# Mixture-of-experts blocks with swapped operands and a staging copy, and other carriers for weights and zeros

### Which function is being tuned?

```python
buf = jnp.zeros((E, C, D)).at[sorted_eid, pos].set(x[tok], mode='drop')   # E=32, C=512, D=256
gu  = jnp.einsum('ech,ehf->ecf', buf, w13)                                # f = 256
g, u = jnp.split(gu, 2, axis=-1)
act = jax.nn.silu(g) * u
eo  = jnp.einsum('eci,eih->ech', act, w2)
```

### What does the change do?

Blocks end without GpSimd's drain (`no_gpsimd_drain=True`). The zeros for `slots_in` go in 17 transfers of half the size, in steps 1 to 3 of attention A in place of 0 to 2, and the loads of `w13` one step later. Attention B's weights are loaded by GpSimd. In the experts the gate and up weights of a block are copied by VectorE, from an address in a register, into one of three staging buffers; these are now stationary and the rows move, in eight instructions of 128 columns, so that silu(g)*u comes out transposed. The transpose of the activations and its copy are gone. All laps are written out, without a loop; registers are loaded 8 at a time into two sets, on SyncE, TensorE and VectorE.

```diff
-CLEAR_BLOCKS = 16
+CLEAR_BLOCKS = 8
...
-        block = ctx.enter_context(nc.Block())
+        block = ctx.enter_context(nc.Block(no_gpsimd_drain=True))
...
-                if 3 <= t <= 6 and v == 3:
-                    e = (t - 3) * 8
+                if 4 <= t <= 7 and v == 3:
+                    e = (t - 4) * 8
...
-                if 0 <= t <= 2 and v in (1, 9, 17):
-                    clear_slots(act, g, zeros, t * 3 + v // 8)
+                n = (t - 1) * 6 + v // 4
+                if 1 <= t <= 3 and v % 4 == 3 and n < CLEARS:
+                    clear_slots(act, g, zeros, n)
...
-    eng.load(registers, table[0:1, bass.ds(lap * RING, TABLE_PAD + RING)])
-    return [eng.snap(r, min_val=0, max_val=largest) for r in registers]
+    eng.load(registers[lap % 2], table[0:1, TABLE_PAD + lap * RING:TABLE_PAD + (lap + 1) * RING])
+    return [eng.snap(r, min_val=0, max_val=largest) for r in registers[lap % 2]]
...
+    DEEP, STAGES, LAPS = 4, 3, BLOCKS // RING
...
+        stage = m.sb("stage", [P, STAGES, KD, 2 * INNER])
...
+            def gate_up(j):
                 pe.wait_ge(rows_t_ready, j + 1)
+                pe.wait_ge(staged, j + 1)
                 wait(pe, act_ready, j - 1)
-                for k in range(KD):
-                    last = nc.tensor.matmul(ps_g[:, s % 2, 0:2 * INNER], rows_t[:, s % 4, k],
-                                            g.w13[:, bass.ds(owner_of(s, 1), 1), k, :].rearrange("p o f -> p (o f)"), start=(k == 0), stop=(k == KD - 1))
+                for half in range(2):
+                    for k in range(KD):
+                        last = nc.tensor.matmul(ps_g[:, j % 2, half * P:(half + 1) * P],
+                                                stage[:, j % STAGES, k, half * INNER:(half + 1) * INNER],
+                                                rows_t[:, j % DEEP, k], start=(k == 0), stop=(k == KD - 1))
                 last.then_inc(gu_ready, 1)
...
-                nc.tensor.transpose(ps_o[:, s % 2, D:D + P], act[:, s % 4], ident).then_inc(act_turned, 1)
...
-            pipeline(pe, BLOCKS, [(0, turn), (1, gate_up), (2, turn_act), (3, down)], RING, next_owners)
+            for t in range(BLOCKS + 2):
+                if t < BLOCKS:
+                    turn(t)
+                    if t % RING == 0:
+                        owners[t // RING] = table_lap(pe, g.owner, registers, t // RING, E - 1)
+                if 0 <= t - 1 < BLOCKS:
+                    gate_up(t - 1)
+                if t >= 2:
+                    down(t - 2)
...
-                nc.scalar.copy(act_t[:, s % 4], ps_o[:, s % 2, D:D + P]).then_inc(act_t_ready, 1)
-
-            if load_next:
-                load_next(nc.scalar)
...
+        if load_next:
+            @block.gpsimd
+            def _(pool):
+                load_next(nc.gpsimd)
+                wait_next(pool)
...
+            def stage_weights(j, owner):
+                wait(dve, gu_ready, j - STAGES + 1)
+                nc.vector.tensor_copy(stage[:, j % STAGES].rearrange("p k f -> p (k f)"),
+                                      g.w13[:, bass.ds(owner, 1)].rearrange("p o k f -> p (o k f)")).then_inc(staged, 1)
...
+            for t in range(-1, BLOCKS + 2):
+                if t + 1 < BLOCKS:
+                    if (t + 1) % RING == 0:
+                        held = table_lap(dve, g.owner, registers, (t + 1) // RING, E - 1)
+                    stage_weights(t + 1, held[(t + 1) % RING])
+                if 0 <= t - 1 < BLOCKS:
+                    activate(t - 1)
+                if t >= 2:
+                    move_out(t - 2)
+                if 0 <= t < TILES + 3:
+                    relocate(t)
```

More of the change, by code:

```diff
@@ L108, in then @@
         self.eng.wait_ge(self.sem, self.i * self.per + self.k)
[L111 to L136, removed]
 class Memory:
@@ L1564, in _, with table_lap @@
             read(dve, ("D", B - 1))
-def load_table(eng, table, registers, lap, largest):
-    eng.load(registers, table[0:1, bass.ds(lap * RING, TABLE_PAD + RING)])
-    return [eng.snap(r, min_val=0, max_val=largest) for r in registers]
+def table_lap(eng, table, registers, lap, largest):
+    eng.load(registers[lap % 2], table[0:1, TABLE_PAD + lap * RING:TABLE_PAD + (lap + 1) * RING])
+    return [eng.snap(r, min_val=0, max_val=largest) for r in registers[lap % 2]]
 def ffn_experts(nc, g, tag, load_next, wait_next):
+    DEEP, STAGES, LAPS = 4, 3, BLOCKS // RING
     with ExitStack() as ctx:
         m = Memory(nc, ctx, tag + "_experts")
-        rows, rows_t = m.sb("rows", [P, RING, D]), m.sb("rows_t", [P, 4, KD, P])
-        silu = m.sb("silu", [P, 4, INNER])
-        act, act_t, res = m.sb("act", [P, 4, INNER]), m.sb("act_t", [P, 4, P]), m.sb("res", [P, RING, D])
+        rows, rows_t = m.sb("rows", [P, RING, D]), m.sb("rows_t", [P, DEEP, KD, P])
+        silu, act_t, res = m.sb("silu", [P, DEEP, P]), m.sb("act_t", [P, DEEP, P]), m.sb("res", [P, RING, D])
+        stage = m.sb("stage", [P, STAGES, KD, 2 * INNER])
         ps_t, ps_g, ps_o = m.ps("ps_t", [P, 2, 512]), m.ps("ps_g", [P, 2, 512]), m.ps("ps_o", [P, 2, 512])
@@ L1584, in ffn_experts @@
         turned, rows_t_ready, gu_ready = m.sem("turned"), m.sem("rows_t_ready"), m.sem("gu_ready")
-        silu_ready, act_ready, act_turned, act_t_ready = m.sem("silu_ready"), m.sem("act_ready"), m.sem("act_turned"), m.sem("act_t_ready")
+        silu_ready, act_ready = m.sem("silu_ready"), m.sem("act_ready")
+        staged = m.sem("staged")
         out_ready, res_ready = m.sem("out_ready"), m.sem("res_ready")
@@ L1589, in ffn_experts, with load @@
         ident = g.const("ident")
-        block = ctx.enter_context(nc.Block())
+        block = ctx.enter_context(nc.Block(no_gpsimd_drain=True))
         @block.sync
         def _(sp):
[L1594 to L1600, removed]
+            registers = [[sp.alloc_register(f"{tag}_place{n}_{r}") for r in range(RING)] for n in range(2)]
+            def load(j, place):
@@ L1601, in load, with store @@
                 wait(sp, turned, j - RING + 1)
-                sp.dma_start(rows[:, s], g.slots_in[bass.ds(place[TABLE_PAD + s] * P, P), :]).then_inc(loads[s], 16)
-            def store(j, s, lap):
+                sp.dma_start(rows[:, j % RING], g.slots_in[bass.ds(place * P, P), :]).then_inc(loads[j % RING], 16)
+            def store(j):
                 sp.wait_ge(res_ready, j + 1)
-                sp.dma_start(g.results[bass.ds(j * P, P), :], res[:, s]).then_inc(stores[s], 16)
-            pipeline(sp, BLOCKS, [(7, store), (0, load)], RING, next_places)
+                sp.dma_start(g.results[j * P:(j + 1) * P, :], res[:, j % RING]).then_inc(stores[j % RING], 16)
@@ L1609, in _ @@
+            for t in range(BLOCKS + RING - 1):
+                if t < BLOCKS:
+                    if t % RING == 0:
+                        places = table_lap(sp, g.place, registers, t // RING, E * CAP // P)
+                    load(t, places[t % RING])
+                if t >= RING - 1:
+                    store(t - RING + 1)
             for s in range(RING):
-                sp.wait_ge(stores[s], 16 * (BLOCKS // RING))
+                sp.wait_ge(stores[s], 16 * LAPS)
         @block.tensor
@@ L1613, in _ @@
         def _(pe):
[L1614 to L1624, removed]
+            registers = [[pe.alloc_register(f"{tag}_owner{n}_{r}") for r in range(RING)] for n in range(2)]
@@ L1625, in turn, with owner_of @@
+            owners = {}
+            def owner_of(j):
+                return owners[j // RING][j % RING]
+            def turn(j):
+                pe.wait_ge(loads[j % RING], 16 * (j // RING + 1))
                 wait(pe, rows_t_ready, j - 1)
                 for k in range(KD):
-                    last = nc.tensor.transpose(ps_t[:, s % 2, k * P:(k + 1) * P], rows[:, s, k * P:(k + 1) * P], ident)
+                    last = nc.tensor.transpose(ps_t[:, j % 2, k * P:(k + 1) * P], rows[:, j % RING, k * P:(k + 1) * P], ident)
@@ L1628, in turn @@
                 last.then_inc(turned, 1)
-            def gate_up(j, s, lap):
+            def gate_up(j):
                 pe.wait_ge(rows_t_ready, j + 1)
+                pe.wait_ge(staged, j + 1)
                 wait(pe, act_ready, j - 1)
-                for k in range(KD):
-                    last = nc.tensor.matmul(ps_g[:, s % 2, 0:2 * INNER], rows_t[:, s % 4, k],
-                                            g.w13[:, bass.ds(owner_of(s, 1), 1), k, :].rearrange("p o f -> p (o f)"), start=(k == 0), stop=(k == KD - 1))
+                for half in range(2):
[3 more added lines that the diff above has]
+                                                rows_t[:, j % DEEP, k], start=(k == 0), stop=(k == KD - 1))
@@ L1636, in gate_up, with down @@
                 last.then_inc(gu_ready, 1)
-            def turn_act(j, s, lap):
+            def down(j):
                 pe.wait_ge(act_ready, j + 1)
                 wait(pe, res_ready, j - 1)
```

(53 more changed lines are left out.)

### What does the profiler show before the change?

The page is one execution under the profiler, slowest core; times in us unless marked ns, Lnnn a source line. Parts: engine busy times, 40 slices in busy tenths (PEclk is TensorE's granted clock), DMA queues, the critical chain, the costliest instruction groups (busy, mean ns, idle before and its releaser), DMA issues. The chain is left out here.

```text
span 1439.6 us, 24183 instructions
## 1 busy us (share of the span) xinstructions
PE 1105.6 (77%) x6220; PEld 779.4 (54%) x6221; DVE 786.6 (55%) x2332; ACT 710.2 (49%) x2083; POOL 580.2 (40%) x709
## 2 busy tenths in 40 slices
PE   3577999998429989858989898888999359898300
PEld 2334555553227777635766666666777247777300
DVE  4455888873415333356677676776665344333333
ACT  3045777766214444336776767676677124444100
POOL 3023466667500000145555756665456310000376
PEclk8679999999659999969999999999999679999755
DMA  3766444522354444311001100110000234444344
GB/s 109 240 196 202 126 145 145 150 67 83 137 153 151 138 145 139 109 50 30 19 15 31 40 31 31 41 34 30 8 23 31 95 96 143 142 142 146 105 121 120
DMA packets 121039, 142.47 MB, mean 99 GB/s; under 512 B 14512, under 2 KB 110640, under 8 KB 119792
## 3 DMA queue, kind: packets, MB, share of 16 engines
q1 hardware_dynamic: 78192, 77.99, 18.3%
q0 software_dynamic: 12288, 33.57, 7.4%
q10 hardware_dynamic: 30464, 29.79, 6.5%
HBM read 76.02 MB, written 65.14 MB: 98 GB/s over the span
## 5 line engine op out<-in xcount | busy, mean ns | idle before, releaser
L1634 PE MATMUL f_experts_ps_g<-g_w,f_experts_rows_t 128*128 x768 | 203.4, 388 | 8.8 <-ACT f_experts_rows_t L1654 6.7
L1227 POOL TENSOR_SCALAR g_w<-g_w,b_share 128x256 f32<-128x256 f32 x128 | 137.8, 1076 | 119.7 <-DVE b_share L1495 117.3
L1677 DVE TENSOR_TENSOR f_experts_act<-f_experts_silu,f_experts_ps_g 128x128 f32<-128x128 f32 x192 | 55.3, 288 | 229.4 <-ACT f_experts_silu L1659 229.4
L974 DVE TENSOR_REDUCE a_row_max<-a_ps_m 128x2 bf16<-128x512 f32 (+1 forms) x192 | 129.6, 683 | 61.9 <-PE a_ps_m L747 60.5
L1220 POOL DMA_INDIRECT b_got<-results,g_slot_out x64 | 70.4, 1100 | 221.0 <-ACT b_weights_q_scale L1106 207.8
L1362 ACT ACTIVATE g_w<-b_ps_s,b_peak 128x256 f32<-128x256 f32 x256 | 119.5, 474 | 77.2 <-DVE b_peak L1502 76.9
L875 ACT ACTIVATE a_probs<-a_ps_s 128x512 f32<-128x512 f32 x192 | 113.9, 603 | 88.3 <-PE a_ps_s L715 87.9
L1728 POOL DMA_INDIRECT store_got<-results,g_slot_out x64 | 63.9, 999 | 212.1 <-PEq L1746 192.9
L1654 ACT COPY f_experts_rows_t<-f_experts_ps_t 128x256 f32<-128x256 f32 x192 | 71.4, 373 | 149.6 <-PE f_experts_ps_t L1627 115.6
L1634 PEld LDWEIGHTS f_experts_ps_g<-g_w,f_experts_rows_t 128*128 128x128 f32 x768 | 133.4, 194 | 21.7 <-issue 10.4
L1264 PE MATMUL b_ps_s<-b_k_t,b_weights_q_t 128*128 128x256 f32 x512 | 136.0, 389 | 1.2 <-ACT g_w L1362 1.2
(11 more groups left out here) (293 smaller groups left out, 2430.6 us busy)
## 6 DMA issues: line engine op xcount, KB each, us to landing
f_experts_rows<-slots_in SPq DMA_DIRECT2D x192, 128.0 KB, 2.1
results<-f_experts_res SPq DMA_DIRECT2D x192, 128.0 KB, 1.7
slots_in<-a_zeros ACTq DMA_DIRECT2D x8, 2048.0 KB, 8.7
g_w<-a_scratch SPq DMA_DIRECT2D x48, 192.0 KB
g_w<-in_w ACTq DMA_DIRECT2D x4, 2048.0 KB
g_w<-in_w SPq DMA_DIRECT2D x6, 1024.0 KB, 8.6
a_scratch<-a_parts_t SPq DMA_DIRECT2D x8, 512.0 KB, 3.2
a_k_t<-a_scratch SPq DMA_DIRECT2D x72, 32.0 KB
```

Source lines behind the costliest of these rows:

```text
L974: nc.vector.tensor_reduce(row_max[:, c, first:first + reps], ps_m[:, n % 2].rearrange("p (r s) -> p r s", s=(c + 1) * P), AX.X, ALU.max).t ...
L1227: nc.gpsimd.tensor_scalar(probs[:, n % PROBS, 0], probs[:, n % PROBS, 0], share[:, n % SMALL, 0:1], None, ALU.mult).then_inc(p_scaled, 1)
L1634: last = nc.tensor.matmul(ps_g[:, s % 2, 0:2 * INNER], rows_t[:, s % 4, k], g.w13[:, bass.ds(owner_of(s, 1), 1), k, :].rearrange("p o f -> ...
```

### How fast was the old version?

| what | value |
|---|---|
| time, median of 3 runs | 1433.69 us (1433.51 to 1436.54) |
| the profiled execution | 1441.33 us, span 1439.6 us |
| TensorE busy | 1105.6 us (77%) |
| VectorE busy | 786.6 us (55%) |
| ScalarE busy | 710.2 us (49%) |
| GpSimd busy | 580.2 us (40%) |
| gate-and-up products, L1634 | 768 instructions, 203.4 us busy, 388 ns each |
| first experts phase | first row load issued at 408.07 us, next block's first work at 606.27 us |
| second experts phase | last result store issued at 1348.0 us, first gather of the last block at 1350.9 us |

### Faster or slower?

Run time went down by 5.6%.

The changed kernel takes 1355.39 us (median of 4 runs, 1351.53 to 1357.02) against 1434.03 us before (median of 4, 1433.51 to 1436.54): the ratio is 0.944, with a 95% interval of 0.942 to 0.947, or 78.6 us by the medians. Executions of one kernel differ by 3 to 8 us, once by 13. The profiled one of after was the quickest of its four (1351.53 us, span 1349.8 us), that of before a long one (1441.33 us).

A forecast was written before the change was run, and what follows sets the result against it. TensorE was taken to bound the experts' blocks; start -10, period -21, laps -17, staging copy +11 and drains -3 summed to -40 us, so 1394 us, range 1370 to 1422.

The forecast's parts named there:

- the stall at the laps: Experts, TensorE's 1.4 us a lap of register loading: halved by 8 registers and no loop, 24 laps, -17 us.
- the staging copy: Experts, VectorE's copy of 512 columns, at most 0.84 us: 0.3 us a block in each phase's first 19 blocks, +11 us.
- the drains: Ends of blocks: leaving out GpSimd's drains saves some 3 us.
- the zeros: Attention A: moving the zeros from step 0 changes nothing, within 4 us.
- the period: Experts' steady stretch: without the activations' transpose a block takes 1.51 us, not 1.62; over 2 x 96 blocks -21 us.
- the start of the experts: First experts block: GpSimd issues attention B's weights instead of ScalarE, saving 10 of 16.3 us before the first copy.
- the strongest way to the other side: Experts: weight loads not hidden, 0.19 us a product, 192 blocks cost 115 us, about 1505 us; chance of slower 0.08.

### Why was the prediction wrong?

The direction was right, the gain only half: 40 us were forecast and 78.6 measured, so that the time, 1355.4 us, lies below the range. The main cause of the gain lies in the experts, and it is two parts of one size: the new lap scheme and the swapped operands, together 53 us of the 78.6. With the laps written out and 8 registers loaded in two sets, and nothing else changed, the kernel before went from 1435.4 to 1408.8 us, -26.6. With all of the change but the swap it took 1381.7 us, so the swap brings the other -26.3. Put back one at a time into the changed kernel, the drains cost 11.0 us, the weight loads on ScalarE 8.0 and the old zeros, with the loads of `w13`, 5.5. Together that is 77.4 us of the 78.6. Taken by the ratios to the kernel before, which came out 1 to 3 us longer in these runs, the last three are 9, 7 and 4 us, the first two 28 each, and the sum is 76.

Against the prediction's terms: the stall at the laps gave some 20 us more than forecast, the staging copy did not cost its 11, the drains gave 8 more and the zeros 5.5, while the period gave 5 less and the start of the experts 2 less.

- **The stall at the laps.** TensorE stood about 1.4 us at each of 24 laps while registers were loaded. The prediction halved it for half the registers and no loop, -17 us. This is the step that failed most, and twice: the wait is less than the price of a lap, and nearly all of it went. Counted from one gate-and-up group to the next, a lap cost 1.7 us in the kernel before. About 0.6 us were the hardware loop's (with the loop alone written out the lap cost 1.1, the wait 0.83 after 1.42, and the kernel became 13 us quicker); the next 0.5 to 0.6 us went with 8 registers in two sets, loaded behind the transposes, -13 us more; and the last 0.45 to 0.55 us a lap, 11 to 13 us in all, went when the operands were swapped too. That is about -37 us. Why the last part went with the swap is not shown.
- **The block's period.** The mechanism was right: TensorE bounds the block, the transpose of the activations goes, and eight products of 128 columns with twice the weight loads take about what four of 256 took. The period was put at 1.51 us and is 1.55, after 1.62 or 1.63, so 192 blocks give -16 us, not -21. The eight products take 0.90 us to the start of the down product, 0.11 each, and their eight weight loads run beside them: 0.97 us of loads, begun 0.10 us ahead of 1.06 us of products. So the strongest way to the other side, 0.19 us a product because weight loads are not hidden, did not come (its sum was also a little off: 1394 + 115 is 1509, not 1505). The Trainium skill's page "TensorE: Matmul & The Clock Gate", section "Step-by-step: what each phase is for", has TensorE pull weight loads ahead of products under way; the trace agrees.
- **The staging copy.** It was charged 11 us, for blocks in which VectorE also relocates slots. In such a block it costs nothing; only VectorE's own register load, which the prediction did not count, costs some 2 us in all at the laps among them. The copy takes 0.42 us, where the bound from a copy out of PSUM had been 0.84: as much for 512 columns within SBUF as for 256 from PSUM. The Trainium skill's page "VectorE: DVE Perf Modes", section "The perf-mode tier table (the rule you actually need)", gives a 32-bit copy within SBUF twice the plain rate; the trace fits that. A block of after with the relocation in it, VectorE and TensorE in the timeline:

```profile
404.56 1.06 PE L1615 MATMUL f_experts_ps_g<-f_experts_rows_t,f_experts_stage 128*128 128x128 f32 x8
404.62 0.42 DVE L1677 COPY f_experts_res<-f_experts_ps_o 128x256 f32<-128x256 f32 x1
...
404.96 0.15 DVE L1688 TENSOR_TENSOR g_slot_out<-g_slot_out,f_experts_moved 128x4 uint32<-128x4 uint32 x1
405.03 0.28 DVE L1687 TENSOR_REDUCE f_experts_moved<-f_experts_hot 128x4 f32<-128x128 f32 x1
...
405.22 0.28 DVE L1685 TENSOR_TENSOR f_experts_hot<-f_experts_hot,g_shift 128x128 f32<-128x128 f32 x1
...
405.42 0.28 DVE L1683 TENSOR_TENSOR f_experts_hot<-g_consts,g_first 128x128 f32<-128x128 f32 x1
...
405.62 0.42 DVE L1666 COPY f_experts_stage<-g_w 128x512 f32 x1
...
405.96 0.29 DVE L1672 TENSOR_TENSOR f_experts_act_t<-f_experts_silu,f_experts_ps_g 128x128 f32<-128x128 f32 x1
...
406.11 1.06 PE L1615 MATMUL f_experts_ps_g<-f_experts_rows_t,f_experts_stage 128*128 128x128 f32 x8
```

  VectorE has no gap left, and TensorE's period is 1.55 us (406.11 - 404.56) as in any other block. By these rows a copy of 0.84 us would have made such blocks longer: the term was mis-sized through the price of the copy.
- **The first experts' start.** Forecast -10 us, because ScalarE issued eight weight loads ahead of its first copy; measured -8.0: with these loads put back on ScalarE the kernel took 1363.4 us, and the stretch from the first row load to the first result store 21.0 us in place of 13.2. The first copy now follows the first transposes by 0.7 us. Right in mechanism and near in size.
- **The drains.** Put at -3 us, they cost 11.0 when put back (1366.4 us). From the last scatter to the next block's first row load 9.4 and 7.8 us became 4.0 and 3.8. The trace of before had shown 9.8 and 7.9 us there; the prediction's 3 us rested on no row.
- **The zeros.** Left at nothing, within 4 us; 5.5 us by the medians (1360.9 us with them and the loads of `w13` put back), of uncertain size. TensorE's waits for two transfers at attention A's beginning are 28.5 us with the large, early zeros and 19.2 us with the small, later ones.

### What carries over to other kernels?

A stall that recurs at the head of every lap is worth the price of all its laps, and it is not split by counting what stands in it: write the loop out, shorten the load, and move it behind work, one after the other, and look each time at the distance from lap to lap and not at the wait alone (1.7 us against 1.42 here). A gap at a block's end behind scatters can be more than their landing: 5.4 of 9.4 us and 4.0 of 7.8 were GpSimd's drain here, and putting the drain back alone showed it. An engine that is first on the next stage's path should not issue transfers ahead of its own work: eight issues were 16 us of ScalarE's queue and made the kernel 8.0 us longer, while GpSimd issued them in 5.9 us and then stood idle for 160.

### What did the runs show of the hardware?

- A hardware loop round eight blocks cost TensorE about 0.6 us a lap beyond the register loads: 1.42 us of waiting with it, 0.83 without, and 1.7 against 1.1 us from group to group.
- A copy of 512 32-bit columns within SBUF took VectorE 0.42 us, as long as one of 256 columns out of PSUM.
- Issuing a transfer is not of even price: on ScalarE the load of `q_norm`, 384 bytes, held the queue for 7.0 us, the load of `w_a` for 5.1, their neighbours 0.5 to 1.0. On GpSimd the same two took 0.57 and 0.74 us.
- With GpSimd's drain at a block's end behind scatters GpSimd stood 7.75 us, without it 2.42.
